# Weight turns, maxima and halves rearranged in the quantized feed-forward tail of a cross-attention layer

**Profile.** The page is one execution under the profiler, slowest core; times in us unless marked ns, Lnnn a source line. Parts: engine busy times, 40 slices in busy tenths (PEclk is TensorE's granted clock), DMA queues, the critical chain, the costliest instruction groups (busy, mean ns, idle before and its releaser), DMA issues.

```text
span 291.9 us, 5678 instructions
## 1 busy us (share of the span) xinstructions
PE 216.2 (74%) x1857; PEld 178.0 (61%) x1857; DVE 194.9 (67%) x544; ACT 168.1 (58%) x458; POOL 138.9 (48%) x144
## 2 busy tenths in 40 slices
PE   1851909999899799799998898888859993000992
PEld 0440707777777677577776776666659993000991
DVE  4200216659687689587789577775675599998934
ACT  1220406779579577578788487785535499293110
POOL 0440078569969887777997696862200000000000
PEclk9985675999999999999999999999959999555898
DMA  6485874685665694667677546300000000000003
GB/s 190 125 232 131 233 245 142 169 250 148 163 174 125 163 276 119 165 173 188 159 244 173 133 126 164 102 3 2 0 2 0 0 2 2 0 0 0 0 0 112
DMA packets 18146, 33.84 MB, mean 116 GB/s; under 512 B 2386, under 2 KB 12866, under 8 KB 18118
## 3 DMA queue, kind: packets, MB, share of 16 engines
q1 hardware_dynamic: 17768, 33.08, 41.5%
q10 hardware_dynamic: 350, 0.42, 0.5%
HBM read 25.07 MB, written 8.42 MB: 115 GB/s over the span
## 4 chain that ended last, share of the span: by engine, by line
PE 52%; DVE 14%; issue 12%; DMA 9%; ACT 7%; SPq 3%; POOL 1%; ACTq 0%; DVEq 0%; POOLq 0%
PE bank L459 13%; PE bank L440 6%; PE bank L428 6%; PE bank L421 6%; PE bank L631 5%; PE bank L624 5%; PE bank L477 4%; DMA x_sb<-in_x 4%; ACT region_z L701 3%; PE bank L496 2%; DMA q_rows<-region_k 2%; DVE part L1031 2%; PE bank L415 2%; DVE stats L822 2%; DVE region_z L1021 2%
## 5 line engine op out<-in xcount | busy, mean ns | idle before, releaser
L345 POOL TENSOR_TENSOR region_z<-region_bias,mask_add 100x722 f32<-100x722 f32 x64 | 95.8, 1514 | 39.5 <-DMA region_bias<-rel_row 19.7
L701 ACT ACTIVATE region_z<-region_z,nmax 100x361 f32<-100x361 f32 x128 | 76.2, 598 | 27.4 <-DVE nmax L843 26.9
L843 DVE CUSTOM_DVE_ANT_0 region_z<-bank,region_z 100x361 f32<-100x361 f32 x128 | 64.7, 522 | 15.9 <-PE bank L440 15.9
L459 PEld LDWEIGHTS bank<-ident_sb,region_z 100*121 100x121 f32 x384 | 56.5, 190 | 24.5 <-issue 15.6
L440 PE MATMUL bank<-region_k,region_q 128*100 128x362 f32 x128 | 51.6, 406 | 26.5 <-DMA region_q<-q_rows 9.6
L459 PE MATMUL bank<-ident_sb,region_z 100*121 100x100 f32 x384 | 65.8, 282 | 5.1 <-ACT region_z L701 2.6
L852 DVE COPY region_v<-bank 121x300 f32<-121x300 f32 x64 | 30.0, 469 | 29.0 <-PE bank L459 28.9
L440 PEld LDWEIGHTS bank<-region_k,region_q 128*100 128x100 f32 x128 | 22.4, 176 | 30.2 <-issue 18.4
L709 ACT COPY region_v<-bank 121x300 f32<-121x300 f32 x64 | 25.8, 403 | 25.5 <-PE bank L459 23.1
L631 PE MATMUL bank<-region_q,region_k 128*128 128x400 f32 x48 | 11.6, 379 | 26.0 <-DVE region_q L1066 26.0
L421 PE MATMUL bank<-region_c,region_w 128*128 128x361 f32 x64 | 28.2, 536 | 0.0
(11 more groups left out here) (104 smaller groups left out, 310.7 us busy)
## 6 DMA issues: line engine op xcount, KB each, us to landing
region_k<-k_rows SPq DMA_DIRECT2D x32, 362.0 KB, 4.8
k_rows<-region_k SPq DMA_DIRECT2D x16, 362.0 KB, 5.1
region_q<-q_rows SPq DMA_DIRECT2D x64, 50.0 KB, 2.0
region_c<-in_ctxT SPq DMA_DIRECT2D x8, 363.0 KB, 6.3
region_bias<-rel_row SPq DMA_DIRECT2D x4, 564.1 KB
q_rows<-region_k SPq DMA_DIRECT2D x8, 200.0 KB, 3.2
x_sb<-in_x SPq DMA_DIRECT2D x4, 200.0 KB
out_y<-x_sb SPq DMA_DIRECT2D x4, 200.0 KB
```

The lines of the kernel that those rows point to most:

```text
L345: nc.gpsimd.tensor_tensor(mbias[:, k % 4], bias_sb[:, 2 * p:2 * p + 2, :], mask_add[:, b:b + 1, :].to_broadcast([TQ, 2, TK]), ALU.add).the ...
L459: mm = nc.tensor.transpose(bk[0:KT, t * TQ:(t + 1) * TQ], prob[:, n % PSLOTS, t * KT:(t + 1) * KT], ident_sb[0:TQ, 0:TQ])
L701: nc.scalar.activation(prob[:, n % PSLOTS, 0:TK], prob[:, n % PSLOTS, 0:TK], ACT.Exp, bias=nmax[:, n % PSLOTS:n % PSLOTS + 1], scale=-1.0, ...
L843: nc.vector.tensor_tensor_reduce(out=prob[:, n % PSLOTS, 0:TK], in0=bank[S_BANKS[n % 3]][0:TQ, 0:TK], in1=mbias[:, n // 2 % 4, n % 2, :], ...
```

**Starting point.**

| what | value |
|---|---|
| time, median of 3 runs | 296.61 us (295.76 to 297.55) |
| time of the profiled execution | 293.91 us |
| its span | 291.9 us |
| PE, DVE, ACT, POOL busy in the span | 74%, 67%, 58%, 48% |
| mean granted TensorE clock | 0.903 |
| one gate conversion to int16, 128x800, on VectorE (six of them 3.37 us) | 0.56 us |
| end of the last result addition | 286.99 us |

**Task.**

```python
def act_qdq(x):                      # 16 bits, one scale for the tensor
    qmax = 2.0 ** 15 - 1.0
    scale = jnp.maximum(jnp.max(jnp.abs(x)) / qmax, 1e-12)
    return jnp.clip(jnp.round(x / scale), -qmax - 1.0, qmax) * scale

def _L0_ffn_ref(x, w_gate, w_up, w_down):
    x = act_qdq(x)
    up = act_qdq(x @ lpbq_dequant(w_up).T)
    gate = act_qdq(x @ lpbq_dequant(w_gate).T)
    sig = fixed_qdq_u16(jax.nn.sigmoid(gate))
    gate = act_qdq(gate * sig)
    o = act_qdq(gate * up)
    return o @ lpbq_dequant(w_down).T

x = x + _L0_xattn_ref(ctx, _layernorm(x), mask, Wq, Wk, Wv, Wo, rel_bias)
x = x + _L0_ffn_ref(_layernorm(x), w_gate, w_up, w_down)
```

**Patch.** Three of the nine weight turns, with their splits, go between heads of the last batch, as does batch 6's output projection. Blocks of `wT` get places of their own. The last batch's normalization moves from GpSimd to VectorE but for the power. A maximum crosses by one matmul that spreads the 128 values to every partition, and VectorE reduces them there. Gate groups use the high products first. Up groups alternate the halves; the last seven stay in PSUM and are read there. Four of six gate conversions go to ScalarE. The down product goes by halves of the tokens.

```diff
-        FILLS = 6
+        FILLS = 4
-        W_GATE = 3
+        W_STEPS = (1, 6, 12)
+        LAST_WO_STEP = 11
+        W_BANKS = (F_BANK, F_BANK, O_BANKS[0], F_BANK, T_BANKS[1], O_BANKS[1], O_BANKS[0], T_BANKS[1], T_BANKS[1])
+        W_FREED = {1: 1, 3: 2, 7: 5, 8: 8}
+        EVACUATED = GROUPS - 7
+        GATE_DVE = 2
...
-            normalize(slice(B - 1, B), ln2_var, ln2_rstd, B, xn2_done)
-            pool.wait_ge(fill_done, FILLS)
-            nc.gpsimd.partition_all_reduce(gmax[:, 4:5], amax[:, 4:5], P, RMAX)
-            for n in range(1, 5):
-                pool.wait_ge(amax_ready, n + 1)
-                nc.gpsimd.partition_all_reduce(gmax[:, n:n + 1], amax[:, n:n + 1], P, RMAX).then_inc(gmax_ready, 1)
+            pool.wait_ge(ln2_var, B)
+            nc.gpsimd.tensor_tensor(rstd[:, B - 1:B], veps[:, B - 1:B], mhalf[:, B - 1:B], ALU.pow).then_inc(ln2_rstd, 1)
...
+            def spread_max(n, rows, out):
+                pe.wait_ge(amax_ready, n + 1)
+                nc.tensor.matmul(out, amax[0:rows, n:n + 1].to_broadcast([rows, P]), ident_sb[0:rows, 0:rows],
+                                 start=True, stop=True).then_inc(amax_spread, 1)
...
+                if b == B - 1:
+                    if h in W_STEPS:
+                        r = W_STEPS.index(h)
...
+                        turn_weights(r)
+                    if h == LAST_WO_STEP:
+                        pe.wait_ge(w_low, 2)
+                        project_out(b - 1, bk)
...
             for r in range(GROUPS):
                 m, hf, fc = group(r)
-                if fc == 0 and m == 0:
-                    pe.wait_ge(x_low, B // 4 * (hf + 1))
+                if m == 0 and fc == 0:
+                    pe.wait_ge(x_high, B // 4 * (hf + 1))
...
+                if r in (4, 6):
+                    turn_weights(7 + r // 6)
+                if r in (5, 6, 7):
+                    pe.wait_ge(w_low, (4, 7, 9)[r - 5])
...
+                if r == 2 * FC + 1:
+                    pe.wait_ge(gu_copied, 9)
+                    spread_max(1, P, bank[X_BANK][:, 0:P])
...
-                for k in range(KC):
-                    for ws, xs in PRODUCTS:
+                for ws, xs in HIGH_FIRST:
+                    if m == 0 and fc == 0 and xs == 1:
+                        pe.wait_ge(x_low, B // 4 * (hf + 1))
+                    for k in range(KC):
...
+            pe.wait_ge(uint_done, FC)
+            for hf in range(2):
+                for k in range(FC):
+                    pe.wait_ge(o_high, FC * hf + k + 1)
                     for dm in range(KC):
+                        down(hf, dm, k, HIGH_FIRST[:2])
+                    pe.wait_ge(o_low, FC * hf + k + 1)
+                    for dm in range(KC):
+                        mm = down(hf, dm, k, HIGH_FIRST[2:])
+                        if k == FC - 1:
+                            mm.then_inc(down_made, 1)
+                    if hf == 1 and k == 3:
+                        turn_results(0)
+            turn_results(1)
...
+            nc.scalar.activation(spare[:], ident_sb[:, 0:1], ACT.Sigmoid)
...
             for fc in range(FC):
-                act.wait_ge(gint_done, fc + 1)
+                if fc < GATE_DVE:
+                    act.wait_ge(gint_dve, fc + 1)
+                else:
+                    act.wait_ge(gint_act, fc - GATE_DVE + 1)
                 nc.scalar.activation(gate[:, fc, :], g_int[:, fc, :], ACT.Sigmoid, scale=scl[:, 1, 1:2]).then_inc(sig_done, 1)
...
+                if 2 * FC + 1 + fc < EVACUATED:
+                    copy_group(2 * FC + 1 + fc)
+                if fc + GATE_DVE < FC:
+                    gate_int(fc + GATE_DVE)
...
+            for fc in range(4):
+                up_int(fc)
+            gated_int(1)
+            gated_int(2)
+            up_int(4)
+            gated_int(3)
+            up_int(5)
+            gated_int(4)
+            gated_int(5)
...
+            gated(0)
+            largest_gated(0)
+            for fc in range(1, FC - 1):
+                largest_up(fc - 1)
+                gated(fc)
+                largest_gated(fc)
+            largest_up(FC - 2)
+            largest(2, FC + 1, largest_up(FC - 1))
+            gated(FC - 1)
+            scale_of(2, scl[:, 0, 1:2])
+            largest(3, FC, largest_gated(FC - 1))
```

More of the change, by code:

```diff
@@ L137, in build, with w_block, w_tile @@
         unit = sb("unit", [P, 2])
[L138 to L140 removed]
+        spare = sb("spare", [P, 1])
+        W_AT = (((0, 512, 1024), (ksize, ksize + 512, ksize + 1024)), ((1536, 2048, 2560), (3072, 3584, 4096)),
+                ((ksize + 1536, ksize + 2048, ksize + 2560), (ksize + 3072, ksize + 3584, ksize - 512)))
+        def w_block(r, part):
+            at = W_AT[r // 3][part][r % 3]
+            return region_k[:, at:at + 512]
+        def w_tile(m, part, col):
+            at = W_AT[m][part][col // 512] + col % 512
+            return region_k[:, at:at + P]
         xq = region_q[:, 0:2 * KC * NTOK].rearrange("p (s k n) -> p s k n", s=2, k=KC)
[L142 removed]
+        oq = [t.rearrange("p (k n) -> p k n", k=FC) for t in (region_q[:, 0:FC * NTOK], region_k[:, 0:FC * NTOK])]
         gate, up = (t[:, 0:FC * NTOK].rearrange("p (c n) -> p c n", c=FC) for t in (region_z, region_bias))
@@ L598, in _ @@
                 turn_tokens(c)
-            pe.wait_ge(res_done, B)
[L600 to L607, removed]
+            turn_weights(4)
@@ L616, in _ @@
                 if r == 2:
[L617 to L620, removed]
-                    pe.wait_ge(gu_copied, r - 7)
-                for k in range(KC):
-                    for ws, xs in PRODUCTS:
-                        mm = nc.tensor.matmul(bank_of(r)[:, 0:HALF], wT[:, m, ws, k * FF + fc * P:k * FF + (fc + 1) * P],
-                                              xq[:, xs, k, hf * HALF:(hf + 1) * HALF], start=(k == 0 and (ws, xs) == PRODUCTS[0]),
-                                              stop=(k == KC - 1 and (ws, xs) == PRODUCTS[-1]))
+                    pe.wait_ge(xint_act, 2)
@@ new lines, in _ @@
+                if r == 16:
+                    pe.wait_ge(gmax_ready, 2)
+                for ws, xs in HIGH_FIRST:
+                    if m == 0 and fc == 0 and xs == 1:
+                        pe.wait_ge(x_low, B // 4 * (hf + 1))
+                    for k in range(KC):
+                        mm = nc.tensor.matmul(bank_of(r)[:, 0:HALF], w_tile(m, ws, k * FF + fc * P),
+                                              xq[:, xs, k, hf * HALF:(hf + 1) * HALF], start=(k == 0 and (ws, xs) == HIGH_FIRST[0]),
+                                              stop=(k == KC - 1 and (ws, xs) == HIGH_FIRST[-1]))
@@ L627, in _ @@
                 mm.then_inc(gu_made, 1)
+            pe.wait_ge(gu_copied, EVACUATED)
+            for n in range(2, 5):
+                spread_max(n, P, bank[X_BANK][:, 0:P])
             def down(hf, dm, k, products):
                 for ws, xs in products:
-                    mm = nc.tensor.matmul(bank[2 * hf + dm][:, 0:HALF], wT[:, 2, ws, k * DM + dm * P:k * DM + (dm + 1) * P],
+                    mm = nc.tensor.matmul(bank[2 * hf + dm][:, 0:HALF], w_tile(2, ws, k * DM + dm * P),
                                           oq[xs][:, k, hf * HALF:(hf + 1) * HALF], start=(k == 0 and (ws, xs) == HIGH_FIRST[0]),
@@ L780, in copy_group, with gate_int @@
                 nc.scalar.copy((gate, up)[m][:, fc, hf * HALF:(hf + 1) * HALF], bank_of(r)[:, 0:HALF]).then_inc(gu_copied, 1)
-            for r in range(2 * FC + 2):
+            for r in range(2 * FC - 1):
                 copy_group(r)
+                if r in (2, 4):
+                    weights_high(6 + r // 2)
+            act.wait_ge(gate_seen, 1)
+            copy_group(2 * FC - 1)
+            copy_group(2 * FC)
             act.wait_ge(scale_parts, scaled(1))
+            def gate_int(fc):
+                nc.scalar.activation(g_int[:, fc, :], gate[:, fc, :], ACT.Copy, scale=scl[:, 1, 3:4]).then_inc(gint_act, 1)
@@ L802, in _, with up_int @@
-            act.wait_ge(scale_parts, scaled(4))
-            for fc in range(1, FC, 2):
-                nc.scalar.activation(g_int[:, fc, :], up[:, fc, :], ACT.Copy, scale=scl[:, 4, 3:4]).then_inc(oint_act, 1)
+                if 2 * FC + 1 + fc < EVACUATED:
+                    copy_group(2 * FC + 1 + fc)
+                if fc + GATE_DVE < FC:
+                    gate_int(fc + GATE_DVE)
+            def up_int(fc):
+                act.wait_ge(scale_parts, scaled(2))
+                r = 2 * FC + 2 * fc
+                if r + 1 < EVACUATED:
+                    ins = nc.scalar.activation(u_int[:, fc, :], up[:, fc, :], ACT.Copy, scale=scl[:, 2, 3:4])
+                else:
+                    for hf in range(2):
+                        half = slice(hf * HALF, (hf + 1) * HALF)
+                        ins = nc.scalar.activation(u_int[:, fc, half], up[:, fc, half] if r + hf < EVACUATED else bank_of(r + hf)[:, 0:HALF],
```

(115 more changed lines are left out.)

220 lines of the change are left out of this document (97 added, 123 removed).

**Estimate beforehand.** The serial tail, where VectorE and TensorE hand small pieces to each other around five global maxima, was taken as what the change acts on; 1.5 + 0.5 + 3.9 + 0.2 - 1.0 + 0.8 = 5.9 us, 296.6 to 290.7, range 287.0 to 294.3.

**Effect.** Slower: a run takes 3.0% more time than it did.

The changed kernel takes 304.98 us (median of 4, 303.95 to 308.12), the kernel before 297.08 us (median of 4, 295.76 to 301.63): a ratio of 1.030, 95% interval 1.020 to 1.040. The ratio is taken from the fast runs alone, those within 1.5% of the fastest of their kernel, so that 301.63 us does not count in it. The changed kernel is slower; 290.7 us was forecast. The profiled execution took 305.53 us, its span is 303.5 us.

The account below looks back on a forecast made before the run.

Parts of the forecast that it names:

- Token maximum: Serial tail up to the tokens' maximum: three weight turns, batch 6's residual and GpSimd's normalization leave it; 1.5 us gained.
- part comes back as work inside the last batch, whose engines are not full: Token maximum term: some of the moved work returns inside the last batch; the gain is still put at 1.5 us.
- Spreading the first maximum: Token maximum to its scale's reciprocal, 1.6 us: one matmul and one reduction replace two round trips, saving 0.5 us.
- Gate groups: Reciprocal to gate maximum: high products first let TensorE start after about 1.7 instead of 5.4 us; 21.4 us becomes 17.5.
- the lower clock: Gate groups: TensorE begins them in a lower clock; no separate size given.
- Crossings: Gate maximum's crossing saves 0.2 us.
- Gate and product stage: VectorE sets the time and sheds four gate conversions, 0.56 us each, but later sigmoid and delayed product: 1 us lost.
- a later last sigmoid: Gate and product stage: ScalarE, now making the integers, delivers the last sigmoid later; part of the 1 us lost.
- Down: Down product: half tiles start matmuls 0.6 us earlier, eight turns cost 1 us, early results save 1.2; net 0.8 gained.
- results that leave early: Down product: first half's results leave early, saving 1.2 us on the additions, now 1.8 us, and the stores behind.
- The strongest other way: Last batch's weights delay softmax, ScalarE's chain stalls VectorE, together 7 us above count; ends at 298 us; no own chance given.

**Why the prediction was wrong.**

It put the changed kernel at 290.7 us, 5.9 us faster. It took 304.98 us, and the stretch that the change acts on, from the last batch's first exponential to the end, grew from 107.5 to 117.8 us in the profiled runs. The main cause is the work put among the heads of the last batch, together with a low TensorE clock behind it: the token maximum comes 30.1 us after that exponential instead of 24.7, 5.4 of the 10.2 us. With that work taken out again (the three weight turns and splits and the residual behind the heads, the projection late in them) it came after 24.9 us.

The 5.4 us come apart as follows. With batch 6's residual alone moved back, four traces of the same code gave 25.9, 27.2, 27.3 and 29.3 us, with TensorE's clock low for none, 3.4, 3.4 and 10.2 us of that time. In the changed kernel it was low for 10.2 us. So the turns, splits and projection cost 1.2 us at the full clock, the low clock 3.3 us more, and the residual's place among the heads 0.9 us. The clock fell at the same place, 13.1 us after the first exponential, in two of these five traces, after the same work on TensorE (11.6 us busy), and before the residual's wait began; so that wait did not bring it down. In the two traces with none of this work among the heads it did not fall before the token maximum. Whether the work makes the fall more likely is open, with one trace of each kernel.

Point by point:

- **Token maximum, forecast 1.5 us gained, measured 5.4 us lost.** The step that failed is "part comes back as work inside the last batch, whose engines are not full". Room in the engines was taken as room in time, and no term of the sum stands for a wait or for the clock there. In the kernel before, TensorE, ScalarE and VectorE were busy 85%, 82% and 78% of this stretch. VectorE adds the bias two heads ahead of TensorE's turns, and an instruction in its queue that needs TensorE's latest work uses up that lead: the residual waited 3.56 us for its projection, with the next head's scores ready behind it. Moved back, it let the next head start 4.1 us earlier, but at the same low clock VectorE then waited 3.41 us for a turned head that TensorE makes behind the projection; what was put on TensorE delays the heads either way. In the kernel before, with projection and residual moved among the heads, a wait of 2.0 us cost 2.1 us at the full clock. The Trainium skill, "DVE: scalar operands, raw-bit mode, write accounting and state across instructions", section "Flops that outlive an instruction", says that VectorE's queue is one in-order queue; the trace agrees, since the next head's addition begins at 203.69 us, after the residual and its statistics, and not before them.
- **Spreading the first maximum, forecast 0.5 us gained, measured 0.1.** The 1.6 us that it started from are 1.45 us from the end of the maximum. Two round trips became one, but a longer matmul and a reduction over the spread values took their place.
- **Gate groups, forecast 3.9 us gained from the reciprocal to the gate maximum, measured 0.1.** The start came 2.2 us earlier, where 3.7 was forecast from a row at 216.04 us (the first group's matmuls had begun at 215.69 us, so that 3.4 was there to gain), because the sigmoid's table load, 1.28 us, now stood ahead of ScalarE's first token conversion, which began 1.15 us after the scale was ready. The groups then took 18.4 us instead of 16.3: the clock was at its low level over their first 6.1 us, before over 2.6 us. The forecast named the lower clock and did not size it. In a trace where the clock was up throughout, with 20 unused turns on TensorE ahead of them, the groups took 15.6 us.
- **Crossings, forecast 0.2 us gained, measured 2.0 us lost in three.** The forecast gave 0.2 us for the gate's and nothing for the two others, which stand where TensorE is at its low clock. From maximum to reciprocal it took 1.46, 1.70 and 1.70 us, before 0.97, 0.96 and 0.96; with GpSimd's all-reduce put back it was 0.97, 1.10 and 0.96.
- **Gate and product stage, forecast 1 us lost, measured 1.9.** The mechanism that the forecast names, a later last sigmoid, was there, and mis-sized: the gate stage lost 2.1 us, since ScalarE gives a block in 3.0 us, and the product stage, which was to be delayed, gained 0.2. With the conversions back on VectorE the gate stage was 1.1 us shorter and its chain lay on VectorE alone.
- **Down, forecast 0.8 us gained, measured 1.2 lost.** The matmuls did start 0.4 us earlier and the eight turns did cost 1.0 us, as said. The 1.2 us from results that leave early failed to come: VectorE's addition of the first half stands in its queue behind the rescaling of the second, so all four additions came at 296.6 us, after the last matmul, and took 2.5 us as before (the 1.8 us of the forecast are three of the four). The clock came back 4.5 us after the first down matmul, before the change 3.2 us.

The strongest other way named in the forecast, weights that hold up the last batch's softmax and ScalarE's chain that stalls VectorE, together 7 us more than counted, came true: 6.9 us up to the token maximum, the low clock included, and 0.9 us in the gate and product stages. It ended above that way's 298 us because the gate groups, the crossings and the down product also missed, by 3.8, 2.6 and 2.0 us.

**What to carry to other kernels.**

Before work is moved into a loop "with room", look at which engine leads there and put no instruction into the leader's queue that waits for the follower's newest result; the wait of 2.0 us in the kernel before was paid in full, whatever the busy shares say. Look as well at what the new work delays on the follower's own queue: at the same clock, taking the residual out of VectorE's queue gave back 0.9 of the 5.4 us, because the projection still stood ahead of a head's turn on TensorE. Do the same at the end of a kernel, where a first half's results are worth nothing early if their last step is queued behind the second half. Price short TensorE steps in a serial tail at the clock granted there: the 128-column spreading matmul took 0.80 us, and GpSimd's all-reduce, 0.35 us, was the shorter way. And before a difference of two traces is put down to an edit, compare their clocks over the same stretch: here 3.3 us came and went with the code unchanged.

**What the runs showed of the hardware.**

- Low clock is a price per microsecond: 6.0 us of it over the gate groups cost 2.75 us, 0.46 us each, and 3.4 us of it 1.36 us, 0.40 each. In the down product by halves, 3.0 us of it gave 16.85 us and 5.9 us of it 18.15 us, 0.45 us each. At 3.0 us the halves still took 0.4 us longer than the whole-token order before the change at 3.2 us (16.42 us).
- When the clock falls is not fixed by the program: in four traces of the same code it was low for 10.2, 3.4, 3.4 and 0 us between the last batch's first exponential and the token maximum, and that stretch took 29.25, 27.26, 27.24 and 25.95 us. Up to 13.1 us into it TensorE was busy for 11.6 us in each.
- The table load took 1.28 us, and the activation behind it began 0.01 us after its end. The Trainium skill, "ScalarE: Activation LUTs", section "What ACT_TABLE_LOAD costs", gives about 1283 ns for the load, which agrees, and about 1380 ns more for a drain, which this trace does not show.
